# A shifted-window transformer block: second-norm statistics behind the maxima, fc2 in parts, the second transpose in two steps

## The chip, the cores and the metric

The kernel runs on one core of one Trainium2 chip. The metric is the device time of one execution in microseconds. The core's engines have their own instruction streams and meet through semaphores: TensorE (PE; the profile shows its weight loads apart, as PEld), VectorE (DVE), ScalarE (ACT), GpSimd (POOL) and SyncE (SP, which issues the loads and stores of rows here).

## The reference, cut to what matters

The input is 32 images of 56 by 56 tokens with 128 channels, in float32. One block of a shifted-window transformer is computed, with windows of 7 by 7, a shift of 3, 16 heads of 8 channels and a hidden width of 512:

```python
h = layernorm(x, norm1_g, norm1_b)
h = roll(h, (-3, -3))                      # then cut into windows of 49 tokens
q, k, v = split(h @ qkv_w + qkv_b)
attn = softmax((q * SCALE) @ k.T + rel_bias + MASK)
h = roll_back((attn @ v) @ proj_w + proj_b)
x = x + h
m = layernorm(x, norm2_g, norm2_b)
m = gelu(m @ fc1_w + fc1_b) @ fc2_w + fc2_b
out = x + m
```

## The kernel before

**Tiling.** A loop of 16 rounds (NS) takes two images each. A round has 8 units (index j), a unit is 7 rows of both images: 784 tokens in 16 windows, held as 112 partitions by 7 slots by 128 channels (X, and X2 after the residual). A unit has four steps (g = 0 to 3), each for the attention of four of its windows. The body of a round is written out; each engine has its own program with the same loops.

**What a step does.** On PE: scores (L874 and L878, into the four banks AT), turn_maxima (L840), weigh_values of the step before (L892), then a piece of other work, then the wait for st_drained and scores_for_max (L855 and L866, into AT again) for the group two steps on, then a second piece of other work. On VectorE: biased_scores (L663, which drains AT), shift_rows (L681), turn_heads, invert_sums, maxima (L672, which drains AT the second time), turn_back (L705). The next scores wait for the maxima. On ScalarE: the exponentials (L541) and what follows. On GpSimd: the division of the heads (L428), the normalisations (L443) and the additions of biases. So AT is filled and drained twice in each step, and the pieces of other work on PE are what it does during the two drains.

**The other work by step.** Step zero: fc1 (L912), products 0 and 1 ahead of scores_for_max and 2 to 7 behind it, each read by a gelu on ScalarE (L548) into gT. Step one: project_heads (L903), read by the residual (L717) on VectorE; behind scores_for_max the projections Q and K (L823), read by ScalarE (L520). Step two: fc2's first half (L920, read by mlp_out, L725), and behind scores_for_max the values (L833). Step three: turn_windows (L807) for the next unit, and behind scores_for_max fc2's second half and turn_rows (L816): seven transposes of the normalised rows xn2, read by norm2_out (L511) into h2T, which the next unit's fc1 reads. VectorE takes the statistics of the first norm in step zero and those of the second in step one, right after the residual (L649, L653, L656).

**The banks.** All of these products share three banks GB in a fixed order. A use of a bank waits until the last use of that bank has been read:

```python
unit = [*hidden, "Pa", "Pb", "Qa", "Qb", "Ka", "Kb", "Fa", "Va", "Vb", "T1a", "T1b", "Fb", "Ta", "Tb"]
out[key] = (i % 3, n[i % 3])
e.wait_ge(gb_free[b], n + 1)     # wait_bank
```

Names ending in a and b are the two halves (4 and 3 slots, or 8 windows each); P is project_heads, F is fc2, T is the transpose of xn2, T1 that of xn1, H0 to H7 are fc1's products (hidden). Every engine takes its instructions in the written order, and a wait holds all that is written behind it on that engine.

Of the kernel before, what the change touches and what calls it, by code (L numbers as in the profile page):

```python
# [34 lines left out]
IMG, C = 56, 128  # L35
# [81 lines left out]
def general_bank_plan():  # L117


    hidden = [f"H{c}" for c in range(8)]  # L120
    front = ["T0a", "T0b", "Qa", "Qb", "Ka", "Kb", "Va", "Vb", "T1a", "T1b"]
    unit = [*hidden, "Pa", "Pb", "Qa", "Qb", "Ka", "Kb", "Fa", "Va", "Vb", "T1a", "T1b", "Fb", "Ta", "Tb"]
    back = [*((0, x) for x in hidden[:4]), (1, "Pa"), (1, "Pb"), *((0, x) for x in hidden[4:]), (0, "Fa"), (0, "Fb"),
            (1, "Ta"), (1, "Tb"), *((1, x) for x in hidden), (1, "Fa"), (1, "Fb")]

    def plan(uses):
        n, out = [0, 0, 0], {}
        for i, key in enumerate(uses):
            out[key] = (i % 3, n[i % 3])
            n[i % 3] += 1  # L130
        return out, n
    return plan([("front", x) for x in front]), plan([(j, x) for j in range(UNITS) for x in unit]), plan(
        [("back", *key) for key in back])


def swin_program(nc, x, norm1_g, norm1_b, qkv_w, qkv_b, rel_bias_table, proj_w, proj_b, norm2_g, norm2_b,
# [9 lines left out]
    with ExitStack() as ctx:  # L146
# [272 lines left out]
        @block.gpsimd  # L419
        def _(pool):  # L420
            pool.memset(minus_half[:], -0.5).then_inc(consts_set, 1)
            pool.wait_ge(consts_set, 1)
# [15 lines left out]
            def normalise(i, src, dst, n, slots):  # L438

                if slots[0] == 0:  # L440
                    wait_apart(pool, rstd_done[i], n)
                for t in slots:
                    last = pool.tensor_scalar(dst[:, t, :], src[:, t, :], moments[i][:, t, 0:1], rstd[i][:, t:t + 1],  # L443
                                              ALU.subtract, ALU.mult)
                if slots[-1] == WS - 1:
                    last.then_inc(normed[i], 1)
# [6 lines left out]
            def add_fc2_bias(j, n):  # L453
                pool.wait_ge(normed[1], n)
                pool.tensor_tensor(X2[j][:], X2[j][:], bfc2[:].unsqueeze(1).to_broadcast([TOK, WS, C]),
                                   ALU.add).then_inc(x2_biased, 1)
# [12 lines left out]
            with pool.Fori(0, NS) as s:  # L469
                for j in range(UNITS):  # L470
                    nxt, past = (j + 2) % BUFS, (j - 1) % BUFS
                    n1, n2, group = s * UNITS + (j + 3), s * UNITS + (j + 1), s * UG + 4 * j
                    divide_heads(group)
                    inverse_deviation(0, n1)
                    normalise(0, X[nxt], xn1, n1, range(3))
                    divide_heads(group + 1)
                    normalise(0, X[nxt], xn1, n1, range(3, WS))
                    add_proj_bias(nxt, n1)
                    inverse_deviation(1, n2)
                    divide_heads(group + 2)  # L480
                    normalise(1, X2[past], xn2, n2, range(WS))
                    divide_heads(group + 3)
                    add_fc2_bias(past, n2)
            divide_heads(LAST)
            inverse_deviation(1, NS * UNITS + 1)
            normalise(1, X2[BUFS - 1], xn2, NS * UNITS + 1, range(WS))
            add_fc2_bias(BUFS - 1, NS * UNITS + 1)

        @block.scalar
        def _(act):  # L490
# [72 lines left out]
            with act.Fori(0, NS) as s:  # L563
                for j in range(UNITS):
                    odd = (j + 1) % 2
                    for g in range(GROUPS):
                        probabilities(g, s * UG + (4 * j + g))
                        if g == 0:
# [10 lines left out]
                        if g == 3:  # L579
                            norm1_out(s, (j, "T1a"), 0)  # L580
                            norm1_out(s, (j, "T1b"), 1)
                            norm2_out(s, (j, "Ta"), 0)
                            norm2_out(s, (j, "Tb"), 1)
            for c in range(8):
# [7 lines left out]
        def _(dve):  # L592
# [52 lines left out]

            def layernorm_stats(i, src, n):

                for t in range(WS):
                    last = dve.bn_stats(stats[i][:, t, :], src[:, t, :])  # L649
                last.then_inc(stats_done[i], 1)  # L650
                wait_apart(dve, stats_done[i], n)
                for t in range(WS):
# [75 lines left out]

            dve.wait_ge(x_in[0], MOVED)
            layernorm_stats(0, X[0], 1)  # L730
            dve.wait_ge(x_in[1], MOVED)
            dve.wait_ge(normed[0], 1)
            layernorm_stats(0, X[1], 2)
            dve.wait_ge(mneg_set, 1)
# [3 lines left out]
            with dve.Fori(0, NS) as s:  # L738
                u4 = s * UNITS
                for j in range(UNITS):  # L740
                    kinds = window_kinds(j)
                    nxt, past, older = (j + 2) % BUFS, (j - 1) % BUFS, (j - 2) % BUFS
                    for g in range(GROUPS):
# [6 lines left out]
                        invert_sums(group)  # L750
                        if g == 1:
                            residual(s, (j,), past, u4 + (j - 1), s * (2 * MOVED) + (STORED + MOVED * ((j - 1) // BUFS)))
                        maxima((g + 2) % GROUPS, group + 2)
                        turn_back((g - 1) % GROUPS, group, oT[(j if g else j - 1) % 2])
                        if g == 0:
                            dve.wait_ge(x_in[nxt], s * (2 * MOVED) + MOVED * (1 + (j + 2) // BUFS))
                            layernorm_stats(0, X[nxt], u4 + (j + 3))
                        if g == 1:
                            layernorm_stats(1, X2[past], u4 + (j + 1))
                        if g == 2:  # L760
# [8 lines left out]
            residual(0, ("back", 1), 3, NS * UNITS - 1, STORED + MOVED * (2 * NS - 1))  # L769
            layernorm_stats(1, X2[3], NS * UNITS + 1)  # L770
            dve.wait_ge(x2_biased, NS * UNITS + 1)
# [7 lines left out]
        def _(pe):  # L779
# [30 lines left out]

            def turn_rows(s, key):

                for half, x in enumerate("ab"):
                    bank, full = wait_bank(pe, s, (*key, "T" + x))
                    for i in range(HALVES[half]):
                        last = nc.tensor.transpose(bank[:, i * TOK:(i + 1) * TOK],  # L816
                                                   xn2[:, half * HALVES[0] + i, :], ident[:])
                    last.then_inc(full, 1)

# [94 lines left out]

            def fc2(s, key, half):
                wait_all_read(pe, s, [(*key, f"H{4 * half + c}") for c in range(4)])
                bank, full = wait_bank(pe, s, (*key, "F" + "ab"[half]))
                for i in range(HALVES[half]):
                    for c in range(4):
                        last = mm(bank[0:TOK, i * C:(i + 1) * C], gT[half][:, c, i * TOK:(i + 1) * TOK],  # L920
                                  w2[:, c, :], start=(c == 0), stop=(c == 3))
                last.then_inc(full, 1)

# [18 lines left out]
            with pe.Fori(0, NS) as s:  # L942
                for j in range(UNITS):
                    for g in range(GROUPS):
# [10 lines left out]
                        if g == 0:  # L955
                            wait_past_read(pe, s, j, ("Va", "Vb", "T1a", "T1b", "Ta", "Tb"))
                            fc1(s, (j,), (0, 1))
# [3 lines left out]
                        if g == 2:  # L961
                            fc2(s, (j,), 0)
                            wait_all_read(pe, s, [(j, x) for x in ("Qa", "Qb", "Ka", "Kb")])
                        if g == 3:
                            pe.wait_ge(normed[0], s * UNITS + (j + 3))
                            turn_windows(s, (j, "T1"))
                        wait_apart(pe, st_drained, 2 * group + 2)
                        scores_for_max(g2, j2 % 2, kind2)
                        if g == 0:
                            fc1(s, (j,), range(2, 8))  # L970
                        if g == 1:
                            project(s, j, "Q", 0)
# [10 lines left out]
            wait_all_read(pe, NS - 1, [(UNITS - 1, x) for x in ("Ta", "Tb")])  # L983
            fc1(0, ("back", 0), range(4))
            pe.wait_ge(edge_moved, NS * UNITS + 1)
            project_heads(0, ("back", 1), 1)
            fc1(0, ("back", 0), range(4, 8))
            fc2(0, ("back", 0), 0)
            fc2(0, ("back", 0), 1)
            pe.wait_ge(normed[1], NS * UNITS + 1)  # L990
            turn_rows(0, ("back", 1))
# [3 lines left out]
            fc2(0, ("back", 1), 0)  # L995
            fc2(0, ("back", 1), 1)

# [19 lines left out]
```

## Time and profile before

| what | value |
| --- | --- |
| time, median of 3 runs | 4553.94 us (4552.43 to 4554.36) |
| the profiled execution's own time | 4556.24 us |
| its span from first to last instruction | 4554.3 us |
| mean granted clock of TensorE | 0.988 of full speed |
| busy: PE, VectorE, ScalarE, GpSimd | 92%, 83%, 66%, 59% of the span |
| DMA | 123.17 MB, mean 27 GB/s |

The profile is of one execution. A row of a timeline has the start in us, the duration, the engine, the source line, the operation with its tiles, and in brackets the idle time of the engine just before it and what ended that. Several instructions of a line are merged into one row with their count. A matmul of float32 data is two instructions. Ends of matmuls are modelled and hold a drain that the next matmul overlaps. A granted clock of 1.00 is 2.4 GHz, and 0.50 is 1.2 GHz.

### The profile page before, as it was taken

The numbers are of one execution on the slowest core, as the hardware profiler recorded it, in microseconds if no ns is written. First come the engines' busy times: TensorE is split into PE (matmuls) and PEld (weight loads), VectorE is DVE, ScalarE is ACT, GpSimd is POOL, SyncE is SP. The second block draws the span as 40 slices with busy tenths as digits, with TensorE's granted clock in tenths as the row PEclk, the third lists the DMA queues.
The fourth block names the chain that finished last, engine by engine and source line by source line (L and its number), as shares of the span: only waits on it lengthen the run. The fifth ranks groups of instructions, "written<-read, shape, count | busy, mean of one in ns | idle before, by whom it ended". The sixth has DMA issues, their size and how long they took to land.

```text
span 4554.3 us, 211911 instructions
## 1 busy us (share of the span) xinstructions
PE 4201.6 (92%) x88985; PEld 3155.2 (69%) x88985; DVE 3761.9 (83%) x8676; ACT 3025.4 (66%) x4390; POOL 2701.0 (59%) x3362
## 2 busy tenths in 40 slices
PE   3999999999999999999999999999999999999998
PEld 0676777777777776776777677676776777677676
DVE  2788888888888888888888888888888888888886
ACT  0676666667667666666667667666766766666665
POOL 0655656656566565665665665665665656566565
PEclk9999999999999999999999999999999999999999
DMA  2010110111010110110101101101101101011011
GB/s 55 13 28 25 28 28 25 27 28 26 26 28 26 26 28 25 28 27 25 28 25 28 28 24 28 28 24 28 28 24 28 27 25 27 26 28 27 25 28 27
DMA packets 50785, 123.17 MB, mean 27 GB/s; under 512 B 19195, under 2 KB 20315, under 8 KB 49451
## 3 DMA queue, kind: packets, MB, share of 16 engines
q1 hardware_dynamic: 45586, 107.88, 9.1%
q8 instruction: 753, 12.34, 1.2%
q14 instruction: 212, 1.73, 0.1%
q10 hardware_dynamic: 4234, 1.22, 0.1%
HBM read 57.36 MB, written 51.69 MB: 24 GB/s over the span
## 4 chain that ended last, share of the span: by engine, by line
PE 77%; issue 10%; DVE 7%; ACT 4%; ACTq 1%; POOL 0%; DMA 0%; DVEq 0%; POOLq 0%
PE GB L920 19%; PE GB L912 12%; PE AT L878 9%; PE GB L823 8%; DVE probs L663 6%; PE GB L833 5%; PE PV L892 5%; PE GB L903 4%; PE AT L855 4%; PE AT L874 3%; PE AT L866 3%; ACT L548 3%; PE GB L816 2%; ACT gT L548 1%; ACTq L492 1%
## 5 line engine op out<-in xcount | busy, mean ns | idle before, releaser
L443 POOL TENSOR_SCALAR xn<-X,moments,rstd 112x128 f32<-112x128 f32 x1813 | 1413.3, 794 | 27.7 <-POOL rstd L436 27.7
L541 ACT ACTIVATE probs<-probs 113x784 f32<-113x784 f32 x1024 | 877.7, 857 | 576.4 <-DVE probs L663 564.2
L663 DVE TENSOR_TENSOR probs<-AT,bias 113x784 f32<-113x784 f32 x1024 | 948.5, 967 | 340.2 <-PE AT L878 335.5
L672 DVE TENSOR_REDUCE mneg<-AT 113x16 bf16<-113x784 f32 x1028 | 945.2, 961 | 210.4 <-PE AT L866 182.5
L428 POOL TENSOR_TENSOR divided<-by_query,inv 128x112 f32<-128x112 f32 x1026 | 367.8, 379 | 1050.2 <-DVE inv L699 1050.2
L920 PE MATMUL GB<-w,gT 128*112 128x128 f32 x7280 | 863.1, 276 | 8.9 <-issue 3.0
L912 PE MATMUL GB<-h2T,w 128*128 128x448 f32 (+1 forms) x2080 | 799.5, 521 | 43.9 <-ACT gT L548 28.6
L920 PEld LDWEIGHTS GB<-w,gT 128*112 128x112 f32 x7280 | 809.9, 177 | 35.4 <-issue 23.7
L436 POOL TENSOR_TENSOR rstd<-vareps,minus_half 112x7 f32<-112x7 f32 x259 | 388.8, 1501 | 744.8 <-DVE vareps L656 731.1
L548 ACT ACTIVATE gT<-GB,bias 128x448 f32<-128x448 f32 (+1 forms) x1040 | 578.3, 586 | 73.2 <-PE GB L912 51.9
L912 PEld LDWEIGHTS GB<-h2T,w 128*128 128x128 f32 x2080 | 373.8, 193 | 326.8 <-ACT gT L548 124.3
L878 PE MATMUL AT<-qs,ks 32*113 32x98 f32 x16384 | 495.8, 256 | 0.0
L530 ACT COPY vb<-GB 49x512 f32<-49x512 f32 x516 | 298.8, 579 | 291.6 <-PE GB L833 285.4
L878 PEld LDWEIGHTS AT<-qs,ks 32*113 32x113 f32 x16384 | 491.6, 175 | 0.0
L892 PE MATMUL PV<-probs,vb 113*32 113x49 f32 x32832 | 467.1, 209 | 11.9 <-issue 11.9
L520 ACT ACTIVATE qs<-GB,part_bias,parts 128x392 f32<-128x392 f32 x516 | 308.4, 680 | 188.6 <-PE GB L823 188.5
L892 PEld LDWEIGHTS PV<-probs,vb 113*32 113x32 f32 x32832 | 413.3, 111 | 15.7 <-issue 14.3
L823 PE MATMUL GB<-hT,wqkv 128*128 128x392 f32 x1032 | 411.7, 522 | 3.6 <-ACT hT L506 0.9
L649 DVE BATCH_NORM_STATS2 stats<-X 112x6 f32<-112x128 f32 x1813 | 366.7, 274 | 7.5 <-POOL xn L443 7.4
L511 ACT ACTIVATE h2T<-GB,b,g 128x448 f32<-128x448 f32 (+1 forms) x258 | 160.7, 673 | 265.5 <-PE GB L816 265.5
L688 DVE STREAM_TRANSPOSE by_query<-PV 128x448 f32<-128x448 f32 x513 | 327.7, 639 | 1.0 <-PE PV L892 1.0
L855 PE MATMUL AT<-bias_max,rows 49*64 49x392 bf16 (+3 forms) x5136 | 271.1, 302 | 48.2 <-DVE probs L663 48.2
(62 smaller groups left out, 5170.8 us busy)
## 6 DMA issues: line engine op xcount, KB each, us to landing
X<-in_x SPq DMA_DIRECT2D x262, 112.0 KB
out_dram<-X SPq DMA_DIRECT2D x256, 112.0 KB
X<-in_x SPq DMA_DIRECT2D x262, 84.0 KB
out_dram<-X SPq DMA_DIRECT2D x256, 84.0 KB
first_hot<-k_hot SPq DMA_DIRECT2D x2, 1200.5 KB
vb<-k_hot SPq DMA_DIRECT2D x2, 384.5 KB
w<-in_L_conv_fc_w ACTq DMA_DIRECT2D x2, 256.0 KB
bias_scratch<-vb SPq DMA_DIRECT2D x2, 150.1 KB, 2.8
```

The source lines that it names most:

```text
L436: pool.tensor_tensor(rstd[i][:], vareps[i][:], minus_half[:], ALU.pow).then_inc(rstd_done[i], 1)
L443: last = pool.tensor_scalar(dst[:, t, :], src[:, t, :], moments[i][:, t, 0:1], rstd[i][:, t:t + 1], ALU.subtract, ALU.mult)
L541: nc.scalar.activation(tile, tile, ACT.Exp).then_inc(probs_ready, 1)
L548: nc.scalar.activation(gT[half][:, part, 0:n], bank[:, 0:n], ACT.Gelu, bias=bias1[:, part:part + 1]).then_inc(free, 1)
L663: dve.tensor_tensor(probs[g % 2][0:ROWS_USED, strips, cols].rearrange("p r (w c) -> p r w c", c=PAIR), AT[0:ROWS_USED, strips, cols].rearr ...
L672: dve.tensor_reduce(mneg[g % 2][:, 2 * p:2 * p + 2, 0:2 * GW], AT[0:ROWS_USED, 2 * p:2 * p + 2, 0:SLOT].rearrange("p r (a k) -> p r a k", ...
L823: mm(bank[:, 0:SLOT], wqkv[:, w * C:(w + 1) * C], hT[:, half * SLOT:(half + 1) * SLOT], start=True, stop=True).then_inc(full, 1)
L855: mm(AT[HALF * part:HALF * part + m, i, cols].rearrange("p (w c) -> p w c", c=PAIR), rows16[r:r + N, 0:m], bias_max[r:r + N, of, i].unsque ...
L878: last = mm(AT[0:ROWS_USED, i, PAIR * w:PAIR * w + PAIR].rearrange("p (e q) -> p e q", e=2), ks[odd][rows, GW * g + w, 0:ROWS_USED], qs[od ...
L892: last = mm(cols[32 * cg:32 * cg + 32, w], vb[j % 2][0:ROWS_USED, GW * g + w, BLOCK * (2 * cg + p):BLOCK * (2 * cg + p + 1)], tiles[:, cg, ...
L912: mm(bank[:, 0:n], w1[:, part * C:(part + 1) * C], h2T[:, t:t + n], start=True, stop=True).then_inc(full, 1)
L920: last = mm(bank[0:TOK, i * C:(i + 1) * C], gT[half][:, c, i * TOK:(i + 1) * TOK], w2[:, c, :], start=(c == 0), stop=(c == 3))
```

## The change

Six edits, in four engines' programs and the order of banks.

- VectorE, step one: maxima and turn_back come before the residual and the second norm's statistics (bn_stats). Its moments (bn_aggr and the addition of epsilon), until now right behind the statistics, come in step two, between maxima and turn_back.
- PE, step two: of fc2's first half 8 of 16 products stay ahead of scores_for_max, 8 go behind it, in front of the values. The wait for the reads of Q and K stands between.
- PE, step three: 2 of 12 products of fc2's second half go ahead of scores_for_max, 10 stay behind. Only the first four transposes of xn2 (Ta) follow.
- PE, step zero of the next unit: the other three (Tb) come after weigh_values, ahead of fc1's first product. Tb becomes the first use of a unit in the order of banks; its place in the sequence over all units stays the same.
- ScalarE: norm2_out of Tb moves from the end of step three to the start of the next step zero, ahead of the exponentials.
- GpSimd: the second norm waits for the moments in step two; its slots are normalised as 0 to 3 (first signal), 4, then the division of step three, then 5 and 6 (second signal).

The diff, cut to its core:

```diff
-    unit = [*hidden, "Pa", "Pb", "Qa", "Qb", "Ka", "Kb", "Fa", "Va", "Vb", "T1a", "T1b", "Fb", "Ta", "Tb"]
+    unit = ["Tb", *hidden, "Pa", "Pb", "Qa", "Qb", "Ka", "Kb", "Fa", "Va", "Vb", "T1a", "T1b", "Fb", "Ta"]
...
@@ gpsimd
-                if slots[-1] == WS - 1:
+                if slots[-1] == WS - 1 or i == 1 and slots[-1] == HALVES[0] - 1:
                     last.then_inc(normed[i], 1)
...
+                    divide_heads(group + 2)
                     inverse_deviation(1, n2)
-                    divide_heads(group + 2)
-                    normalise(1, X2[past], xn2, n2, range(WS))
+                    normalise(1, X2[past], xn2, n2, range(HALVES[0]))
+                    normalise(1, X2[past], xn2, n2, range(HALVES[0], HALVES[0] + 1))
                     divide_heads(group + 3)
+                    normalise(1, X2[past], xn2, n2, range(HALVES[0] + 1, WS))
                     add_fc2_bias(past, n2)
...
@@ scalar
+                        if g == 0:
+                            norm2_out(s, (j, "Tb"), 1)
                         probabilities(g, s * UG + (4 * j + g))
...
                             norm2_out(s, (j, "Ta"), 0)
-                            norm2_out(s, (j, "Tb"), 1)
...
@@ vector
-            def layernorm_stats(i, src, n):
+            def layernorm_stats(i, src):
 
                 for t in range(WS):
                     last = dve.bn_stats(stats[i][:, t, :], src[:, t, :])
                 last.then_inc(stats_done[i], 1)
+
+            def layernorm_moments(i, n):
+
                 wait_apart(dve, stats_done[i], n)
...
                         invert_sums(group)
-                        if g == 1:
-                            residual(s, (j,), past, u4 + (j - 1), s * (2 * MOVED) + (STORED + MOVED * ((j - 1) // BUFS)))
                         maxima((g + 2) % GROUPS, group + 2)
+                        if g == 2:
+                            layernorm_moments(1, u4 + (j + 1))
                         turn_back((g - 1) % GROUPS, group, oT[(j if g else j - 1) % 2])
...
                         if g == 1:
-                            layernorm_stats(1, X2[past], u4 + (j + 1))
+                            residual(s, (j,), past, u4 + (j - 1), s * (2 * MOVED) + (STORED + MOVED * ((j - 1) // BUFS)))
+                            layernorm_stats(1, X2[past])
...
@@ tensor
+            def turn_rows(s, key, half):
+
+                bank, full = wait_bank(pe, s, (*key, "T" + "ab"[half]))
+                for i in range(HALVES[half]):
+                    last = nc.tensor.transpose(bank[:, i * TOK:(i + 1) * TOK],
+                                               xn2[:, half * HALVES[0] + i, :], ident[:])
+                last.then_inc(full, 1)
...
+            def fc2(s, key, half, first, end):
+
+                b, n = used(s, (*key, "F" + "ab"[half]))
+                if first == 0:
+                    wait_all_read(pe, s, [(*key, f"H{4 * half + c}") for c in range(4)])
+                    wait_bank(pe, s, (*key, "F" + "ab"[half]))
+                for i, c in [divmod(m, 4) for m in range(first, end)]:
+                    last = mm(GB[b][0:TOK, i * C:(i + 1) * C], gT[half][:, c, i * TOK:(i + 1) * TOK],
+                              w2[:, c, :], start=(c == 0), stop=(c == 3))
+                if end == 4 * HALVES[half]:
+                    last.then_inc(gb_full[b], 1)
...
                         if g == 0:
-                            wait_past_read(pe, s, j, ("Va", "Vb", "T1a", "T1b", "Ta", "Tb"))
+                            pe.wait_ge(normed[1], s * (2 * UNITS) + 2 * j + 1)
+                            turn_rows(s, (j,), 1)
+                            wait_past_read(pe, s, j, ("Va", "Vb", "T1a", "T1b", "Ta"))
                             fc1(s, (j,), (0, 1))
...
                         if g == 2:
-                            fc2(s, (j,), 0)
-                            wait_all_read(pe, s, [(j, x) for x in ("Qa", "Qb", "Ka", "Kb")])
+                            fc2(s, (j,), 0, 0, 8)
                         if g == 3:
                             pe.wait_ge(normed[0], s * UNITS + (j + 3))
                             turn_windows(s, (j, "T1"))
+                            fc2(s, (j,), 1, 0, 2)
+                        if g == 2:
+                            wait_all_read(pe, s, [(j, x) for x in ("Qa", "Qb", "Ka", "Kb")])
                         wait_apart(pe, st_drained, 2 * group + 2)
                         scores_for_max(g2, j2 % 2, kind2)
                         if g == 0:
-                            fc1(s, (j,), range(2, 8))
+                            fc1(s, (j,), (2, 3))
+                            wait_apart(pe, *read_count(s, (j, "Tb")))
+                            fc1(s, (j,), range(4, 8))
...
                         if g == 2:
+                            fc2(s, (j,), 0, 8, 16)
                             values(s, j)
                         if g == 3:
-                            fc2(s, (j,), 1)
-                            pe.wait_ge(normed[1], s * UNITS + (j + 1))
-                            turn_rows(s, (j,))
+                            fc2(s, (j,), 1, 2, 12)
+                            pe.wait_ge(normed[1], s * (2 * UNITS) + 2 * (j + 1))
+                            turn_rows(s, (j,), 0)
```

The front and the back of the kernel, which handle the first and the last unit once, are changed to match.

## Rows read from the trace of the kernel before

**Rows 1.** Page, engines' busy time and the clock by slices of the span.
```profile
PE 4201.6 (92%) x88985; PEld 3155.2 (69%) x88985; DVE 3761.9 (83%) x8676; ACT 3025.4 (66%) x4390; POOL 2701.0 (59%) x3362
...
PEclk9999999999999999999999999999999999999999
```

**Rows 2.** Timeline of PE, one unit from step three on.
```profile
2005.57 0.35 PE L874 MATMUL AT<-shift,select 32*128 32x392 bf16 x4 [0.38 <-DVE mneg L672]
...
2008.77 0.52 PE L855 MATMUL AT<-bias_max,rows 49*64 49x392 bf16 x8 [0.38 <-DVE probs L663]
...
2012.29 0.84 PE L816 MATMUL GB<-ident,xn 112*128 112x112 f32 x7
2013.05 0.34 PE L874 MATMUL AT<-shift,select 32*128 32x392 bf16 x4
...
2015.14 1.74 PE L912 MATMUL GB<-h2T,w 128*128 128x448 f32 x4
...
2019.00 3.28 PE L912 MATMUL GB<-h2T,w 128*128 128x448 f32 x10 [0.36 <-ACT gT L548]
2022.21 0.34 PE L874 MATMUL AT<-shift,select 32*128 32x392 bf16 x4
...
2026.65 3.19 PE L823 MATMUL GB<-hT,wqkv 128*128 128x392 f32 x8
2030.12 0.35 PE L874 MATMUL AT<-shift,select 32*128 32x392 bf16 x4 [0.28 <-issue]
...
2032.21 3.74 PE L920 MATMUL GB<-w,gT 128*112 128x128 f32 x32
...
2039.06 0.35 PE L874 MATMUL AT<-shift,select 32*128 32x392 bf16 x4 [0.37 <-DVE mneg L672]
```

**Rows 3.** Table of waits: who for whom, us in total, times, longest.
```profile
PE AT L874 <- DVE mneg L672: 60.0, 160, 0.5
...
PEld GB L823 <- DVE X L717: 47.9, 160, 0.4
```

**Rows 4.** Timeline of PE's weight loads, step one.
```profile
2027.26 1.01 PEld L823 LDWEIGHTS GB<-hT,wqkv 128*128 128x128 f32 x4 [0.31 <-DVE X L717]
2028.92 0.30 PEld L823 LDWEIGHTS GB<-hT,wqkv 128*128 128x128 f32 x2 [0.66 <-ACT qs L520]
```

**Rows 5.** Timeline of VectorE, step one.
```profile
2026.58 1.09 DVE L717 TENSOR_TENSOR X<-GB,X 112x512 f32<-112x512 f32 x2
2027.88 1.86 DVE L672 TENSOR_REDUCE mneg<-AT 113x16 bf16<-113x784 f32 x2 [0.21 <-DVE X L717]
...
2030.09 1.38 DVE L649 BATCH_NORM_STATS2 stats<-X 112x6 f32<-112x128 f32 x7
```

**Rows 6.** Timeline of GpSimd, the second norm before step three.
```profile
2003.09 5.45 POOL L443 TENSOR_SCALAR xn<-X,moments,rstd 112x128 f32<-112x128 f32 x7
```

**Rows 7.** Timeline of ScalarE, end of step three and step zero.
```profile
2012.87 1.25 ACT L511 ACTIVATE h2T<-GB,b,g 128x448 f32<-128x448 f32 x2 [1.98 <-PE GB L816]
2015.26 1.74 ACT L541 ACTIVATE probs<-probs 113x784 f32<-113x784 f32 x2 [1.15 <-DVE probs L663]
...
2018.31 4.54 ACT L548 ACTIVATE gT<-GB,bias 128x448 f32<-128x448 f32 x8
```

**Rows 8.** Timeline of PE where a round of the loop ends, two cases.
```profile
951.14 0.35 PE L874 MATMUL AT<-shift,select 32*128 32x392 bf16 x4 [2.03 <-issue]
...
2048.97 0.35 PE L874 MATMUL AT<-shift,select 32*128 32x392 bf16 x4 [2.34 <-issue]
...
2053.42 3.28 PE L912 MATMUL GB<-h2T,w 128*128 128x448 f32 x4
```

**Rows 9.** Busy time by stretches, then granted clock, DMA share and GB/s.
```profile
951.14:952.26 1.12, 1.12 (x36) 0.96 (x36) 0.00 (x0) 0.00 (x0) 0.00 (x0) 1.00 0.63 159
...
953.98:957.39 3.41, 3.41 (x67) 2.34 (x64) 1.66 (x4) 2.59 (x4) 0.36 (x2) 0.50 0.02 5
...
2048.97:2050.38 1.41, 1.41 (x36) 1.17 (x36) 0.00 (x0) 0.00 (x0) 0.00 (x0) 0.74 0.52 130
```

More of the change, by code:

```diff
@@ L121, in general_bank_plan @@
     front = ["T0a", "T0b", "Qa", "Qb", "Ka", "Kb", "Va", "Vb", "T1a", "T1b"]
-    unit = [*hidden, "Pa", "Pb", "Qa", "Qb", "Ka", "Kb", "Fa", "Va", "Vb", "T1a", "T1b", "Fb", "Ta", "Tb"]
-    back = [*((0, x) for x in hidden[:4]), (1, "Pa"), (1, "Pb"), *((0, x) for x in hidden[4:]), (0, "Fa"), (0, "Fb"),
+    unit = ["Tb", *hidden, "Pa", "Pb", "Qa", "Qb", "Ka", "Kb", "Fa", "Va", "Vb", "T1a", "T1b", "Fb", "Ta"]
+    back = [(0, "Tb"), *((0, x) for x in hidden[:4]), (1, "Pa"), (1, "Pb"), *((0, x) for x in hidden[4:]), (0, "Fa"), (0, "Fb"),
             (1, "Ta"), (1, "Tb"), *((1, x) for x in hidden), (1, "Fa"), (1, "Fb")]
@@ L420, in _ @@
         def _(pool):
+            pool.memset(xn2[:], 0.0).then_inc(normed[1], 1)
             pool.memset(minus_half[:], -0.5).then_inc(consts_set, 1)
@@ L453, in add_fc2_bias @@
             def add_fc2_bias(j, n):
-                pool.wait_ge(normed[1], n)
+                pool.wait_ge(normed[1], 2 * n + 1)
                 pool.tensor_tensor(X2[j][:], X2[j][:], bfc2[:].unsqueeze(1).to_broadcast([TOK, WS, C]),
@@ L485, in _ @@
             inverse_deviation(1, NS * UNITS + 1)
-            normalise(1, X2[BUFS - 1], xn2, NS * UNITS + 1, range(WS))
+            normalise(1, X2[BUFS - 1], xn2, NS * UNITS + 1, range(HALVES[0]))
+            normalise(1, X2[BUFS - 1], xn2, NS * UNITS + 1, range(HALVES[0], WS))
             add_fc2_bias(BUFS - 1, NS * UNITS + 1)
@@ L582, in _ @@
                             norm2_out(s, (j, "Ta"), 0)
-                            norm2_out(s, (j, "Tb"), 1)
+            norm2_out(0, ("back", 0, "Tb"), 1)
             for c in range(8):
@@ L729, in _ @@
             dve.wait_ge(x_in[0], MOVED)
-            layernorm_stats(0, X[0], 1)
+            layernorm_stats(0, X[0])
+            layernorm_moments(0, 1)
             dve.wait_ge(x_in[1], MOVED)
             dve.wait_ge(normed[0], 1)
-            layernorm_stats(0, X[1], 2)
+            layernorm_stats(0, X[1])
+            layernorm_moments(0, 2)
             dve.wait_ge(mneg_set, 1)
@@ L756, in _ @@
                             dve.wait_ge(x_in[nxt], s * (2 * MOVED) + MOVED * (1 + (j + 2) // BUFS))
-                            layernorm_stats(0, X[nxt], u4 + (j + 3))
+                            layernorm_stats(0, X[nxt])
+                            layernorm_moments(0, u4 + (j + 3))
                         if g == 1:
-                            layernorm_stats(1, X2[past], u4 + (j + 1))
+                            residual(s, (j,), past, u4 + (j - 1), s * (2 * MOVED) + (STORED + MOVED * ((j - 1) // BUFS)))
+                            layernorm_stats(1, X2[past])
                         if g == 2:
@@ L769, in _ @@
             residual(0, ("back", 1), 3, NS * UNITS - 1, STORED + MOVED * (2 * NS - 1))
-            layernorm_stats(1, X2[3], NS * UNITS + 1)
+            layernorm_stats(1, X2[3])
+            layernorm_moments(1, NS * UNITS + 1)
             dve.wait_ge(x2_biased, NS * UNITS + 1)
@@ L809, in turn_windows @@
                     last.then_inc(full, 1)
[L811 to L818, printed above, removed]
+            def turn_rows(s, key, half):
[4 more added lines that the diff above has]
+                last.then_inc(full, 1)
             def project(s, key, name, w):
@@ L913, in fc1 @@
                        stop=True).then_inc(full, 1)
[L915 to L922, printed above, removed]
+            def fc2(s, key, half, first, end):
[8 more added lines that the diff above has]
+                    last.then_inc(gb_full[b], 1)
             pe.wait_ge(normed[0], 1)
@@ L982, in _ @@
             weigh_values(UNITS - 1, GROUPS - 1, LAST)
-            wait_all_read(pe, NS - 1, [(UNITS - 1, x) for x in ("Ta", "Tb")])
+            pe.wait_ge(normed[1], NS * (2 * UNITS) + 1)
+            turn_rows(0, ("back", 0), 1)
+            wait_all_read(pe, NS - 1, [(UNITS - 1, "Ta")])
             fc1(0, ("back", 0), range(4))
+            wait_read(pe, 0, ("back", 0, "Tb"))
             pe.wait_ge(edge_moved, NS * UNITS + 1)
@@ L987, in _ @@
             fc1(0, ("back", 0), range(4, 8))
[L988 to L991, printed above, removed]
+            fc2(0, ("back", 0), 0, 0, 16)
+            fc2(0, ("back", 0), 1, 0, 12)
+            pe.wait_ge(normed[1], NS * (2 * UNITS) + 3)
+            turn_rows(0, ("back", 1), 0)
+            turn_rows(0, ("back", 1), 1)
             wait_read(pe, 0, ("back", 1, "Ta"))
@@ L994, in _ @@
             fc1(0, ("back", 1), range(8))
-            fc2(0, ("back", 1), 0)
-            fc2(0, ("back", 1), 1)
+            fc2(0, ("back", 1), 0, 0, 16)
+            fc2(0, ("back", 1), 1, 0, 12)
 _INS = ["x"] + ["L0_conv_" + n for n in (
```

## The prediction

> **What bounds the kernel now.** The table of engines comes first. TensorE (PE) is busy for 4201.6 of 4554.3 us, the others for 83% or less, and its clock is granted in full in every slice of the page [rows 1]. So the kernel is one long stream of matmuls, and a change can win only the idle time in it, or lose by adding some. There are 16 rounds of the loop with 8 units each, 128 units in all, each of four steps.
>
> The timeline of PE over one unit shows the size of that. Steps begin where L874 begins: step three at 2005.57, zero at 2013.05, one at 2022.21, two at 2030.12, three again at 2039.06 [rows 2]. That is 7.48 + 9.16 + 7.91 + 8.94 = 33.49 us, and 128 of them make 4287 us; the rest is the front, the back and the 15 passes from one round to the next. The reader should look at the brackets. PE stands still four times per unit: 0.37 before step three and 0.38 inside it (waiting for the maxima and for the biased scores, both on VectorE), 0.36 in step zero (waiting for a gelu), 0.28 before step two. Together 1.4 us, or 178 us over 128 units: no gain can be larger. The table of waits says the same for the maxima: 60.0 us in 160 waits [rows 3].
>
> One more row of that table looks harmless: weight loads of L823, the Q and K projections, waited 160 times for the residual, L717 [rows 3]. It says that a projection cannot begin before the residual has read its bank. The plan of banks tells why: three banks go round, so Qb takes the bank of Pa, Ka that of Pb, and Pa and Pb are what the residual reads. In the timeline of weight loads the second projection starts at 2027.26, held 0.31 us by L717, and the fourth at 2028.92, held by ScalarE's read of Qa [rows 4]. The residual itself started at 2026.58, so Qb's load begins 0.68 after the residual does [rows 4, 5].
>
> **Step one: the residual moves behind the maxima.** The maxima of step one now start at 2027.88, after the residual [rows 5]. Without it they would start soon after the maximum pass ends, which is about where the first projection begins, 2026.65 [rows 2]; I put them at 2026.77. Their two reductions and the turn back of the heads behind them took 2030.09 - 2027.88 = 2.21 us [rows 5]. So the residual starts at 2028.98 instead of 2026.58, 2.40 later, and Qb's load at 2029.66. PE does Qa and then has nothing: scores_for_max is behind it, the scores of step two are queued after Kb. The gap is about 2.3 us (Qa ends near 2027.4). Then Qb, Ka and Kb run without a wait, since Pb is read 1.09 after the residual starts and Qa long ago. The price of one projection: all four took 3.19 with two waits in it, and the last, from its load at 2028.92 to the end of that group at 2029.84, 0.92 with its drain; I take 0.70. Three make 2.1, so step two begins at about 2031.75 and not 2030.12: **+1.6 us**. Its bounds are +1.4 (0.65 each, no drain) and +1.8. The 0.28 before step two is gone, which is in that sum already: the maxima now end long before.
>
> Queued behind the residual on VectorE are the second norm's statistics, 1.38 [rows 5], and the biased scores of step two, which need the scores of step two first and so do not become late. SP's load waits on the read of Pb and so starts 2.4 us later; it has most of a unit until its rows are normalised, so I count nothing.
>
> **Step two: fc2's first half in two, moments behind the maxima.** 32 instructions of fc2 took 3.74, 0.117 each [rows 2]. Eight products, 16 instructions, 1.87 us, move from before the maximum pass to behind it. Before the pass 1.87 remain, enough to cover the biased scores; behind it 1.87 plus the values (about 2 us) cover the maxima, which ended 0.38 too late. The wait for Q's and K's reads stands just before the pass: ScalarE has read Kb about 2.3 us into the step (it reads each in 1.2 and Kb's comes last), the pass starts near 4.0. So the 0.37 before step three falls away: **-0.37 us**; bounds 0 and -0.4. The moments (seven short instructions and one more, about 1.2 us) stand ahead of turn_back; VectorE has a spare microsecond there. With them GpSimd's work for the second norm starts about 5 us later than now. Seven slots took 5.45, so 0.78 each [rows 6]; the first four are there about 3.6 us into step three and are asked for at its end, about 6.4, the last two at about the step's end, and asked for 2.0 into the next. Covered; without the cover each microsecond late would be one of PE.
>
> **Step three.** Two products of fc2's second half, 4 instructions, 0.47 us, go in front of the maximum pass and fill the 0.38 there, 0.08 over. Behind it 20 of 24 instructions are left, and 4 of the 7 transposes; seven took 0.84, with a drain of about 0.26 in it, so about 0.1 each [rows 2], three 0.3. In sum +0.08 - 0.47 - 0.29 = **-0.68 us**; bounds -0.5 and -0.76. The maxima still end about 0.3 before the next scores want them: this is the narrowest cover in the change.
>
> **Step zero: Tb ahead of the exponentials.** Now ScalarE starts the exponentials at 2015.26, 2.21 after the step begins, and the first gelu at 2018.31; PE's fourth fc1 product waits for that gelu (0.36), and the step ends 3.9 after the first gelu began [rows 2, 7]. So ScalarE's chain sets the end of this step. The change puts norm2_out of Tb in front of the exponentials in ScalarE's order. Tb's three transposes run behind weigh_values, where fc1 now starts (2015.14), and take about 0.45 with the drain: 2015.6. The copy takes 0.62 (two took 1.25 [rows 7]): 2016.24. The exponentials begin 0.98 later than now, and table load, gelus, the later fc1 products and the end of the step with them: **+0.98 us**, though only 0.3 of work came in. PE's new wait for the read of Tb stands ahead of the fifth fc1 product, which is asked for after the first gelu, and so costs nothing. Bounds: +0.3 (work alone, if the chain had slack) and +1.1.
>
> At the loop ends the step runs at the lower clock and PE rather than ScalarE sets it; for those 15 I take +0.5, 7 us less in all.
>
> **The sum at full clock:** 1.6 - 0.37 - 0.68 + 0.98 = +1.53 us per unit, 196 over 128, less 7: +189.
>
> **The clock.** Between two units PE stands now at the loop's end alone: 2.34 us before 2048.97, then 1.4 of work, then a second gap; in the other case 2.03 us before 951.14 [rows 8]. After the 2.34 the granted clock fell to half (1.2 GHz) within the work that followed, mean 0.74 there; after the 2.03 it was still 1.00 in the work that followed, and fell to 0.50 at 953.98, after the second gap [rows 9]. The new gap of about 2.3 stands in every unit, alone. By the first case the clock falls, by the second it does not; I take every second unit, with never and always as bounds. The price: the stretch from 953.98 on was at 0.50 for 3.41 us [rows 9]; four L912 instructions took 3.28 at the lower level and 1.74 at the upper [rows 2, 8], so 3.41 us there do 1.81 us of work and lose 1.6. Half of 128 by 1.6 is +102, bounds 0 and 205. The Trainium skill, TensorE: Matmul & The Clock Gate, in "A second HAM failure mode: psum-queue depth-cycling", tells of a kernel whose waits between banks in each iteration made the clock go back and forth; by it every unit would pay, and the forecast would be rival two's. The rows bear it out in part only.
>
> The forecast in the profiled execution's own terms is 4556.24 + 189 + 102 = 4847; that execution was 2.3 above the median of the runs, 4553.94, so **4845 us**.
>
> **Rivals.** One: the clock stays full, because a single gap is not enough (the 2.03 us case speaks for it, the 2.34 case against): 4553.94 + 189 = 4743. Two: it falls in nearly every unit: 4743 + 205 = 4948. Three: ScalarE's chain is not delayed, if the transposes of Tb come early enough or the gelus catch up: 4743 - 0.98 x 128 = 4618. That the exponentials started only 1.15 after ScalarE was free [rows 7] speaks for some slack; but that wait ends with the biased scores, which do not move. Four, on the other side: the projections do not wait, the residual having read Pa before Qa ends. Place: Qb's load in step one. Price: step one then gives -0.28 in place of +1.6, the unit -0.28 - 0.37 - 0.68 + 0.98 = -0.35, and 128 give -45: 4509. It decides if the residual starts less than 0.7 us later than now rather than 2.40; the two reductions alone take 1.8, and only an order of VectorE other than the one in the text would allow it.
>
> **How the numbers follow.** Forecast, the clock falling in a fifth to four fifths of the units: 0.50, from 4784 to 4907. Rival one 0.22 (4700 to 4784, with the bounds of the steps), two 0.13 (4907 to 4990), three 0.09 (4560 to 4700), four 0.06. From 4690 to 4950 two cases and the upper part of rival two are left out, about 0.2. A difference of 0.2%, about 9 us, is what a measurement of this kernel can tell from none. Faster 0.06 (rival four), within 0.2% 0.02 (the lower end of rival three), slower 0.92.
>
> **What will show it.** In the new profile: a group of waits of L823's weight load or matmul on L717, some 128 times about 2 us (step one, right); the idle time of L874 on L672 and of L855 on L663 gone (steps two and three); the wait of L912 on L548 near 1.3 us instead of 0.36, and norm2_out of half the size just ahead of the exponentials (step zero); a mean granted clock under 0.988, near 0.966 if every second unit pays (64 times 3.41 us at half of 4845). Wrong it would be if the wait on L717 stays at 0.3, or if the gelus start as early as now.

## The result and the profile after

The changed kernel takes 4863.73 us (median of 4 runs, 4862.69 to 4867.55), the kernel before 4553.18 in the same comparison: a ratio of 1.0685, 95% interval [1.0666, 1.0703]. The forecast was 4845, in a range of 4690 to 4950. One of the four runs of the kernel with both mends (below) took 12470.04 us at a granted clock of 0.325, and the ratio given there is of the other three. In the profiled execution the span is 4865.8 us and the mean granted clock 0.962; before it was 0.988.

The timeline of PE over one unit of the changed kernel, from step three on. The scores of a step are now L887, fc2 is L935, fc1 L925, the projections L836, the transposes of xn2 L829.

```profile
2033.55 0.34 PE L887 MATMUL AT<-shift,select 32*128 32x392 bf16 x4
...
2040.31 0.34 PE L887 MATMUL AT<-shift,select 32*128 32x392 bf16 x4
...
2042.26 0.48 PE L829 MATMUL GB<-ident,xn 112*128 112x112 f32 x3
...
2046.90 3.28 PE L925 MATMUL GB<-h2T,w 128*128 128x448 f32 x10 [0.65 <-ACT gT L552]
2050.11 0.34 PE L887 MATMUL AT<-shift,select 32*128 32x392 bf16 x4
...
2054.55 0.93 PE L836 MATMUL GB<-hT,wqkv 128*128 128x392 f32 x2
2057.61 2.24 PE L836 MATMUL GB<-hT,wqkv 128*128 128x392 f32 x6 [2.13 <-DVE X L726]
2059.78 0.34 PE L887 MATMUL AT<-shift,select 32*128 32x392 bf16 x4
...
2061.70 2.00 PE L935 MATMUL GB<-w,gT 128*112 128x128 f32 x16
...
2064.43 2.00 PE L935 MATMUL GB<-w,gT 128*112 128x128 f32 x16
...
2068.29 0.34 PE L887 MATMUL AT<-shift,select 32*128 32x392 bf16 x4
```

Read the brackets against [rows 2]. The two of 0.37 and 0.38 before and inside step three are gone, and so is the 0.28 before step two. In their place stands one of 2.13 us in step one, between Qa and Qb, put down to the residual (L726 now), and the one in step zero has grown to 0.65. The table of waits (who for whom, us in total, times, longest) says it for the whole run:

```profile
PE GB L836 <- DVE X L726: 272.5, 128, 2.1
...
PE GB L925 <- ACT gT L552: 90.5, 121, 0.9
```

There are 128 waits of 2.1 us, one in each unit; no row of PE at L887 waiting for the maxima and none at L868 waiting for the biased scores is left. VectorE in step one shows why, beside [rows 5]: maxima, turn_back, and only then the residual, 2.20 us after the maxima began.

```profile
2054.68 1.86 DVE L681 TENSOR_REDUCE mneg<-AT 113x16 bf16<-113x784 f32 x2
2056.45 0.59 DVE L714 STREAM_TRANSPOSE oT<-divided 128x224 f32<-128x224 f32 x1
2056.88 1.14 DVE L726 TENSOR_TENSOR X<-GB,X 112x512 f32<-112x512 f32 x2
```

ScalarE in step zero, beside [rows 7]: the copy of Tb (0.63) comes first and the exponentials begin 3.00 after the step does, not 2.21.

```profile
2042.78 0.63 ACT L515 ACTIVATE h2T<-GB,b,g 128x336 f32<-128x336 f32 x1 [1.64 <-PE GB L829]
2043.31 1.59 ACT L545 ACTIVATE probs<-probs 113x784 f32<-113x784 f32 x2
2044.92 1.28 ACT L552 ACT_TABLE_LOAD   x1
2046.21 4.54 ACT L552 ACTIVATE gT<-GB,bias 128x448 f32<-128x448 f32 x8
```

The gap does not do the same thing each time. Busy time by stretches, two units of the changed kernel that follow each other (the gap, then Qb, Ka and Kb up to step two; behind the five engines stands the granted clock):

```profile
2018.98:2021.11 2.13, 0.00 (x1) 0.01 (x1) 2.13 (x5) 1.25 (x2) 2.13 (x3) 1.00 0.00 0
2021.11:2024.70 3.59, 3.59 (x7) 1.50 (x8) 1.86 (x8) 2.46 (x4) 2.93 (x3) 0.59 0.37 105
2055.48:2057.61 2.13, 0.00 (x1) 0.00 (x1) 2.13 (x5) 1.25 (x2) 2.13 (x3) 1.00 0.00 0
2057.61:2059.78 2.17, 2.17 (x6) 1.05 (x7) 1.86 (x8) 1.21 (x3) 2.09 (x3) 1.00 0.23 59
```

The same gap of 2.13 us, and behind it once a mean clock of 0.59 and 3.59 us for three projections, once the full clock and 2.17.

All lengths of steps from here on are medians over the units, from the start of a step's first scores to that of the next step's in the timeline of PE. Low time is 2 x (1 - mean granted clock) x span.

| kernel | step zero | one | two | three | clock | low time, us |
| --- | --- | --- | --- | --- | --- | --- |
| before | 9.16 | 7.93 | 8.89 | 7.50 | 0.988 | 109 |
| changed | 9.80 | 9.67 at full clock | 8.69 | 6.78 | 0.962 | 370 |

The 9.67 is the step of the unit shown, 2050.11 to 2059.78. In 51 of the 128 units the step takes no more than 9.8; the median over all units, those at the lower clock included, is 10.59.

### The profile page after: what moved, and what is told of

It is laid out like the page before. It is cut to its first block, busy times and chain, and to the rows that moved or that the text cites. A ratio compares the mean times of both kernels' runs of the same rounds, so it can differ in the third digit from the quotient of the medians.

```text
span 4865.8 us, 212512 instructions
## 1 busy us (share of the span) xinstructions
PE 4331.3 (89%) x88988; PEld 3221.8 (66%) x88988; DVE 3703.1 (76%) x8676; ACT 3026.0 (62%) x4391; POOL 2711.0 (56%) x3363
## 3 DMA queue, kind: packets, MB, share of 16 engines
q14 instruction: 212, 1.74, 0.1%
## 4 chain that ended last, share of the span: by engine, by line
PE 78%; issue 9%; ACT 7%; DVE 4%; ACTq 1%; DVEq 0%; POOL 0%; DMA 0%; POOLq 0%
PE GB L935 18%; PE GB L925 9%; PE AT L891 9%; PE GB L836 8%; PE PV L905 8%; PE GB L846 5%; PE GB L916 5%; PE AT L868 4%; PE AT L887 3%; ACT L552 3%; PE AT L879 3%; PE GB L829 2%; PE GB L821 2%; ACT probs L545 2%; PE PV L853 2%
## 5 line engine op out<-in xcount | busy, mean ns | idle before, releaser
L545 ACT ACTIVATE probs<-probs 113x784 f32<-113x784 f32 x1024 | 861.9, 854 | 211.6 <-DVE probs L672 202.6
L935 PE MATMUL GB<-w,gT 128*112 128x128 f32 x7280 | 913.7, 277 | 4.6 <-issue 0.3
L925 PE MATMUL GB<-h2T,w 128*128 128x448 f32 (+1 forms) x2080 | 798.3, 518 | 91.6 <-ACT gT L552 90.5
L935 PEld LDWEIGHTS GB<-w,gT 128*112 128x112 f32 x7280 | 822.7, 177 | 33.3 <-issue 15.1
L836 PE MATMUL GB<-hT,wqkv 128*128 128x392 f32 x1032 | 502.8, 620 | 273.4 <-DVE X L726 272.5
L925 PEld LDWEIGHTS GB<-h2T,w 128*128 128x128 f32 x2080 | 371.2, 193 | 374.4 <-ACT gT L552 207.5
L524 ACT ACTIVATE qs<-GB,part_bias,parts 128x392 f32<-128x392 f32 x516 | 323.4, 679 | 440.4 <-PE GB L836 440.4
L891 PEld LDWEIGHTS AT<-qs,ks 32*113 32x113 f32 x16384 | 522.0, 185 | 0.4
L891 PE MATMUL AT<-qs,ks 32*113 32x98 f32 x16384 | 516.0, 265 | 0.0
L836 PEld LDWEIGHTS GB<-hT,wqkv 128*128 128x128 f32 x1032 | 204.8, 218 | 461.2 <-DVE X L726 372.4
L515 ACT ACTIVATE h2T<-GB,b,g 128x336 f32<-128x336 f32 (+1 forms) x259 | 175.2, 677 | 523.7 <-PE GB L829 523.7
```

The costliest lines, as they stand in the source:

```text
L545: nc.scalar.activation(tile, tile, ACT.Exp).then_inc(probs_ready, 1)
L836: mm(bank[:, 0:SLOT], wqkv[:, w * C:(w + 1) * C], hT[:, half * SLOT:(half + 1) * SLOT], start=True, stop=True).then_inc(full, 1)
L891: last = mm(AT[0:ROWS_USED, i, PAIR * w:PAIR * w + PAIR].rearrange("p (e q) -> p e q", e=2), ks[odd][rows, GW * g + w, 0:ROWS_USED], qs[od ...
L925: mm(bank[:, 0:n], w1[:, part * C:(part + 1) * C], h2T[:, t:t + n], start=True, stop=True).then_inc(full, 1)
L935: last = mm(GB[b][0:TOK, i * C:(i + 1) * C], gT[half][:, c, i * TOK:(i + 1) * TOK], w2[:, c, :], start=(c == 0), stop=(c == 3))
```

## The experiments

The theory: the loss is Qb's wait for the read of Pa, and the clock that falls in the gap; a smaller part is ScalarE's longer chain in step zero; the parts of fc2 and the moments gain. The main rival: the loss comes from the split transpose and fc2 in parts, and the residual's place is harmless. A second rival: the lower clock costs nothing, since other waits hide it.

**The residual put back** in the changed kernel:

```diff
                         invert_sums(group)
+                        if g == 1:
+                            residual(s, (j,), past, ...)
                         maxima((g + 2) % GROUPS, group + 2)
...
                         if g == 1:
-                            residual(s, (j,), past, ...)
                             layernorm_stats(1, X2[past])
```

> The changed kernel with the residual put back ahead of the maxima of step one; statistics, moments, fc2's parts and the split transpose stay as changed. Theory (the loss is the wait of Qb for the read of Pa, and the clock that falls in that gap): step one goes back to 7.9 us, steps zero, two and three keep what the profile after shows (+0.64, -0.43, -0.72), so -0.51 per unit, -65 in all: 4488 us, and the granted clock back at 0.988. Rival (the loss comes from Tb ahead of the exponentials and from fc2 in parts): the time stays above 4700.

Measured: 4537.56 us, ratio 0.9962 [0.9948, 0.9976], clock 0.988. The loss is gone with this one edit, and the rival falls. The gain is smaller than expected. The steps are 9.80, 7.93, 8.63 and 6.77: +0.64, 0, -0.26 and -0.73, so -0.35 per unit or -45, as step two wins less than I had read off one unit. The other 26 are single steps longer than their median: 19 us of them in step zero, whose mean exceeds its median by 0.60 against 0.45 before, and most of the rest in step three. They do not lie behind the ends of rounds, where the steps zero exceed the median by 50.5 us in all, and by 52.8 before. They lie in the fifth and the eighth unit of a round, with 25.5 us where it was 2.6, and there PE stops in the middle of weigh_values (L906) without a releaser, as in this row:

```profile
2182.19 0.38 PE L906 MATMUL PV<-probs,vb 113*32 113x49 f32 x14 [1.40 <-issue]
```

The table of waits has these stops in its second row here:

```profile
PE AT L888 <- issue: 59.9, 101, 2.6
...
PE PV L906 <- issue: 25.5, 27, 1.6
PE PV L854 <- issue: 24.4, 15, 2.3
```

In the kernel before that middle row was 11.9 us in 21 stops, so this is 14 more; most of the 14 is a part of the 19 in step zero and does not come on top of it. What makes PE stop there was not tried.

**The residual's move alone**, in the kernel before:

```diff
-                        if g == 1:
-                            residual(s, (j,), past, ...)
                         maxima((g + 2) % GROUPS, group + 2)
...
                         if g == 1:
+                            residual(s, (j,), past, ...)
                             layernorm_stats(1, X2[past], u4 + (j + 1))
```

> The kernel before with one edit: residual and second-norm statistics with their moments behind maxima and turn_back in step one. Theory: +1.76 us in step one of each unit, 225 in all, and some 134 for the lower clock, so 4910 us, slower than the whole change, with the granted clock near 0.962. Rival (the rest makes the loss): 4553 to 4600 us and a clock of 0.988.

Measured: 4901.96 us, ratio 1.0757 [1.0739, 1.0775], clock 0.962. One move out of the six edits makes more than the whole loss; the others gave some back. The wait is that of the changed kernel to within a tenth (L717 is the residual, L822 the projections), with the old stops beside it:

```profile
PE GB L822 <- DVE X L717: 272.6, 128, 2.1
...
PE AT L854 <- DVE probs L663: 48.4, 128, 0.4
PE AT L873 <- DVE mneg L672: 47.9, 128, 0.5
```

**The gap filled with unread work**, in the changed kernel:

```diff
+                            project_half(s, j, "Q", 0, 0)
+                            pe.wait_ge(pv_read, group + 2)
+                            for _ in range(3):
+                                mm(PV[:, 0:SLOT], wqkv[:, 0:C], hT[:, 0:SLOT], start=True, stop=True)
+                            project_half(s, j, "Q", 0, 1)
-                            project(s, j, "Q", 0)
```

project_half, added above it, is one of the two products of project. The wait on pv_read, also new, is for VectorE's last read of the PV bank.

> The changed kernel with three more products of the form of a projection between Qa and Qb, written to the PV bank where nobody reads them (about 2 us of work, the gap is 2.1). They change nothing that is waited for, so the wait stays and only the idle time of PE is gone. Theory (the clock falls because of the gap and costs what it halves): the lower clock's 375 us shrink to the loop ends' 106, half of the difference is 134: 4730 us, granted clock 0.988. Rival (the lower clock is hidden behind other waits and costs nothing): 4864 us.

Measured: 4751.64 us, ratio 1.0429 [1.0412, 1.0446], clock 0.987. Step one is 9.67 in nearly every unit: the wait ends as it did, but the clock stays up, and 112 of the 134 us expected come back for added work. The second rival falls.

**A third of that filling** (`range(1)`), so that a gap of 1.48 remains:

> The changed kernel with one unread product (0.7 us) between Qa and Qb where the filled gap had three, so that PE idles about 1.4 us there instead of 2.1; the wait ends at the same time. Theory (it is the length of the gap that makes the clock fall): a gap of 1.4 us leaves the clock up, and the time is that of the filled gap, about 4752 us, with a granted clock near 0.987. Rival (any wait for a bank in each unit lets the clock go down): near 4864 us, clock 0.962.

Measured: 4742.99 us, ratio 1.0416 [1.0399, 1.0434], clock 0.988. In the timeline of PE, Qa, the unread product (L1002), the gap and Qb:

```profile
2002.82 0.93 PE L841 MATMUL GB<-hT,wqkv 128*128 128x392 f32 x2
2003.58 0.82 PE L1002 MATMUL PV<-hT,wqkv 128*128 128x392 f32 x2
2005.88 0.93 PE L841 MATMUL GB<-hT,wqkv 128*128 128x392 f32 x2 [1.48 <-DVE X L726]
```

A wait for a bank of 1.48 us in each unit leaves the clock up, one of 2.13 lets it fall in a part of the units. So it is the length that counts here, and not that PE waits for banks in each unit. The clock's price is 4863.73 - 4742.99 = 121 us (the two ratios, 1.0685 and 1.0416, give 122), and the rest of the loss, 190 us, is the longer steps.

**Tb on VectorE**, in the changed kernel, the residual still late:

```diff
+            def second_rows_out(s, key):
+                bank, free = wait_filled(dve, s, (*key, "Tb"))
+                dve.tensor_scalar(h2T[:, HALVES[0] * TOK:WS * TOK], bank[:, 0:HALVES[1] * TOK], g2[:, 0:1], b2[:, 0:1],
+                                  ALU.mult, ALU.add).then_inc(free, 1)
...
                         biased_scores(g, kinds, group)
+                        if g == 0:
+                            second_rows_out(s, (j,))
...
-                        if g == 0:
-                            norm2_out(s, (j, "Tb"), 1)
                         probabilities(g, s * UG + (4 * j + g))
```

> The changed kernel with one mend: norm2_out of Tb on VectorE behind the biased scores of step zero, the residual still behind the maxima. Theory (Tb ahead of the exponentials costs 0.64 us per unit whatever step one does): 82 us less than the changed kernel, 4782 us, with the clock as low as there, 0.962. Rival (the gelus or the maxima set step zero's end): 4864 us.

Measured: 4741.43 us, ratio 1.0420 [1.0403, 1.0438], clock 0.973. Step zero is back at 9.16, worth the 82 expected. Some 40 more came from the clock, which was not expected to move: the gap in step one is the same, 128 times 2.1 us, and the low time went from 370 to 256.

```profile
PE GB L842 <- DVE X L724: 272.8, 128, 2.1
```

So the same gap made the clock fall in fewer units of this kernel. How often it falls is not a property of the gap alone. What else decides stays open: the unit is shorter by 0.64 here, PE's waits on the gelus went with it (90.5 us in the changed kernel, 13.4 here), and the two kernels were not run side by side. The length of step zero by itself does not decide, as it is 9.16 in the kernel with the residual's move alone too, and the clock there is 0.962.

**fc2 in parts alone**, in the kernel before: fc2 and its calls as in the change, nothing else.

```diff
-                            fc2(s, (j,), 0)
+                            fc2(s, (j,), 0, 0, 8)
...
+                            fc2(s, (j,), 1, 0, 2)
                         wait_apart(pe, st_drained, 2 * group + 2)
                         scores_for_max(g2, j2 % 2, kind2)
...
+                            fc2(s, (j,), 0, 8, 16)
                             values(s, j)
```

> The kernel before with fc2's halves in parts and nothing else. Theory (the parts need the moments out of the way): the residual, statistics and moments of step one still make VectorE begin the biased scores of step two 2.6 us into the step, so they end at 4.4; with half of fc2's first half gone from in front of the pass, PE is there at 4.0 and stands about 0.6, which eats the 0.37 won behind it; step three wins 0.4. In all -0.1 to -0.2 per unit: 4530 to 4545 us. Rival (the parts alone carry the gain of steps two and three, 0.26 and 0.4): 4470 us.

Measured: 4555.73 us, ratio 1.0002 [0.9992, 1.0011]. Step three goes from 7.50 to 7.05, step two from 8.89 to 9.31: the gain of one is the loss of the other. The stop moved rather than went. First PE in step two, then VectorE, where the statistics of step one and their moments hold the biased scores up to 2.6 us into the step (begun at 2034.25):

```profile
2036.35 2.00 PE L922 MATMUL GB<-w,gT 128*112 128x128 f32 x16
2038.83 0.52 PE L855 MATMUL AT<-bias_max,rows 49*64 49x392 bf16 x8 [0.49 <-DVE probs L663]
```

```profile
2034.21 1.39 DVE L649 BATCH_NORM_STATS2 stats<-X 112x6 f32<-112x128 f32 x7
2035.75 0.58 DVE L653 BATCH_NORM_AGGREGATE moments<-stats 112x2 f32<-112x6 f32 x7 [0.15 <-DVE stats L649]
2036.37 0.57 DVE L656 TENSOR_SCALAR vareps<-moments 112x7 f32<-112x7 f32 x1
2036.85 1.84 DVE L663 TENSOR_TENSOR probs<-AT,bias 113x784 f32<-113x784 f32 x2
```

The theory named the place and took the stop for about as long (0.6); the step lost 0.42 where the sum allowed 0.3, so the time did not fall at all. The parts of fc2 are worth nothing alone. In the kernel with the residual put back, where the moments come later as well, step two is 8.63 in place of 9.31. The later moments without the parts were not run.

**Both mended**: the residual first, and Tb on VectorE.

> The changed kernel with the residual ahead of the maxima as before, and norm2_out of Tb done on VectorE behind the biased scores of step zero (scale and shift of 128x336 in one instruction) in place of ScalarE ahead of the exponentials. Theory: step zero loses its +0.64 too, so -1.15 per unit, -147: 4406 us. Rival (VectorE's added 0.5 us makes its maxima late, or the gelus set step zero's end anyway): no faster than the kernel with the residual alone put back, 4488 us.

Measured: 4471.61 us, ratio 0.9803 [0.9783, 0.9823]. Steps of 9.16, 7.93, 8.63 and 6.79: -0.97 per unit or -124, of which 84 arrive, so the time is 65 above the 4406 expected. The difference of 40 is again in single steps longer than their median, 27 us more of them in step zero than in the kernel before, and 22 of these in the fifth and the eighth units of the rounds. VectorE's added instruction makes no step's median longer.

**Three mended**: that kernel, and VectorE's wait for the residual's own writes moved from the end of residual to just ahead of the statistics.

```diff
-                wait_all_read(dve, s, [(*key, "Pa"), (*key, "Pb")])
...
+                            wait_all_read(dve, s, [(j, "Pa"), (j, "Pb")])
                             layernorm_stats(1, X2[past])
```

> The kernel with the residual first and Tb on VectorE, and one more edit: VectorE's wait for the residual's own two writes, which holds the maxima of step one 0.2 us, moves behind turn_back, ahead of the statistics that need it. Theory: the 0.28 us that PE stands before step two falls to almost nothing, 0.25 by 128 is 32: 4440 us. Rival (that stop is not the maxima's but the projections' own end): 4471 us, as without it.

Measured: 4416.39 us (4404.93 to 4423.81), ratio 0.9691 [0.9674, 0.9707], better than both kernels. Against the kernel with both mends the ratios differ by 0.0112, some 51 us. Step one falls from 7.93 to 7.61, 41 us over 128 units, and single longer steps are fewer by 9 us. In the timeline of VectorE the maxima follow the residual at once, where [rows 5] had 0.21 between them, and PE's step two begins without a bracket:

```profile
2036.50 1.16 DVE L724 TENSOR_TENSOR X<-GB,X 112x512 f32<-112x512 f32 x2
2037.58 1.85 DVE L679 TENSOR_REDUCE mneg<-AT 113x16 bf16<-113x784 f32 x2
```

```profile
2036.55 3.20 PE L844 MATMUL GB<-hT,wqkv 128*128 128x392 f32 x8
2039.81 0.35 PE L895 MATMUL AT<-shift,select 32*128 32x392 bf16 x4
```

## Why the prediction was right, and where its sizes were off

**Step one** was the step that decided, and it came as worked out: the residual 2.20 behind the maxima (2.21 forecast), a gap of 2.13 (2.3), +1.74 us per unit (+1.6). Undone, the loss was gone; done alone, the loss was there.

**Step two** won 0.26 and not 0.37. The stop before step three went, as forecast, but the step then lasts 8.63 in the median where I had taken all of the stop off 8.94; one unit stood for all, and the median before was 8.89. GpSimd's later work was covered, as forecast: PE's transposes of xn2 stand without a bracket in the unit shown (L829).

**Step three** won 0.73, with 0.68 forecast; the narrow cover of its maxima held.

**Step zero** lost 0.64, where the sum had 0.98. Tb's transposes were done 2.47 into the step, not 2.55, and the exponentials began 0.79 later, not 0.98; then the second of them no longer waited for its scores, as it had before (it began at 2016.14, when VectorE had ended them at 2016.11), and the pair took 1.59 instead of 1.74 [rows 7]. So the first gelu began 5.90 into the step and not 5.26, which is the 0.64. The slack that was denied to rival three was there in part. The wait on the gelu, 1.3 us by the forecast, is 0.65 in the unit shown and 90.5 / 121 = 0.75 in the mean. The 0.34 that the chain was late by less than forecast explains half of what the unit shown is short. The other half is PE: the three transposes stand in front of fc1 now, so PE itself comes to this wait 0.35 later, 5.94 into the step and not 5.59, which the forecast of the wait left out.

**The ends of rounds** were to cost 7 us less, as step zero behind them would lose 0.5 in place of 0.98. In the changed kernel these steps exceed the median by 50.9 us in all, and by 52.8 before: they lost about 0.5, but as the others lost 0.64, this is 2 us less and not 7. What the sum has no term for is the longer steps in the middle and at the end of a round, with the stops at weigh_values, which cost the mended kernels 26 to 40 us.

**At full clock** the steps make +0.64 + 1.74 - 0.26 - 0.73 = +1.39, 178 over 128 units. With a gap too short for the clock to fall the loss is 190, where 189 was forecast: per unit, step zero lost 0.34 less and step three won 0.05 more than forecast, step one lost 0.14 more and step two won 0.11 less; the 7 us for the ends of rounds did not come in full, and 12 us lie outside the medians. These cancel by luck, so the agreement of the sum says less than that of step one.

**The clock** cost 121, with 102 forecast. The price of one fall holds: 370 - 109 = 261 us more low time, by stretches of 3.41 [rows 9], are some 76 units, and 121 / 76 is 1.6. The lengths of step one say the same: it is over 9.8 us in 77 units of the changed kernel. The share is 0.60 of the units rather than a half. The half was a choice between two cases that disagreed, and that it came this near is luck: with the same gap it was (256 - 109) / 3.41 = 43 units, 0.34, in the kernel with Tb on VectorE. By the Trainium skill, TensorE: Matmul & The Clock Gate, "A second HAM failure mode: psum-queue depth-cycling", a kernel that cycles through PSUM banks in each iteration has short idle times on PE between groups of matmuls, often enough that the clock goes back and forth between its two levels. The traces agree for gaps of 2.13 us, in a part of the units, and not for gaps of 1.48.

Rival one gives the time of the kernel with the shorter gap, 4743 against 4742.99, and so what the change costs without the clock; that it is this close is the luck of the sum above. Rivals two, three and four did not come; four would have needed the residual ahead of the maxima, which is what the mended kernels do.

## What to carry to other kernels

Before moving a reader behind something, look in the order of buffers for who takes over what it reads: here the table of waits already held that wait at 0.3 us, and a move of 2.4 us on VectorE became 2.1 us of standing on PE, in each of 128 units. Price an idle gap on PE by the clock behind it as well; one unread product in it gave back all of that. And a stop taken from one place is won only if what feeds the next place is early too: fc2 in parts alone was worth nothing.

## What the runs showed of the hardware

A gap of 2.13 us on PE, once per unit of some 35 to 37 us, let the granted clock fall to 1.2 GHz in 0.60 of the units in one kernel and in 0.34 in another; gaps of 1.48 us at the same place did so in none that shows in the mean clock (0.988, as before). Work that nobody reads, put into the gap, made the changed kernel 2.5% faster (4863.73 to 4742.99).
